# Letting the rows transform of the second layer follow seven tiles behind the first pointwise products, where it followed three behind

### Which function is being tuned?

```
x = x + L0(gn(x))     # deformable convolution
x = x + L1(gn(x))     # filter in the frequency domain
x = x + L2(gn(x))     # linear attention
x = x + L3(gn(x))     # depthwise and pointwise convolution
```

```
r  = relu(fc1 x); r = relu(conv r); routeing = softmax(fc2 mean(r))
s  = relu(conv3x3 x); spatial_routeing = softmax(fc2_3x3 mean(s))
xp = star_scale * square(relu(einsum('bhwc,mc->bhwm', x, w_pw1))) + star_bias
xf = rfft2(xp)
xs = irfft2(xf * einsum('bfc,hwf->bhwc', routeing, complex_weights))
out = xp * spatial_weight + xs          # spatial_weight from spatial_routeing
out = einsum('bhwm,dm->bhwd', out, w_pw2)
```

### Which lines change?

PE issues the rows transform of tile i - 7 in iteration i in place of tile i - 3, and ACT copies tile i - 8 in place of tile i - 4. All waits stand as they were, on the same semaphores and the same counts for a given tile; no instruction is added or taken away, and DVE, POOL and SP keep their lists.

```
+ROWS_BEHIND = 7
...
-            for i in range(TILES + 3):
+            for i in range(TILES + ROWS_BEHIND):
                 if i < TILES:
...
-                if i >= 3:
-                    n = i - 3
+                if i >= ROWS_BEHIND:
+                    n = i - ROWS_BEHIND
                     pe.wait_ge(s_xpd, n + 1)
...
-            for i in range(TILES + 4):
+            for i in range(TILES + ROWS_BEHIND + 1):
                 if i < TILES:
                     act.wait_ge(s_pw1, i + 1)
                     a.activation(xp[:, i, :], psum[:, i % 4, :], ACT.Relu).then_inc(s_pw1r, 1)
-                if i >= 4:
-                    n = i - 4
+                if i > ROWS_BEHIND:
+                    n = i - ROWS_BEHIND - 1
                     b, t = divmod(n, WT)
                     act.wait_ge(s_f1, n + 1)
```

### What did one profiled run look like?

The page is one execution under the profiler, slowest core; times in us unless marked ns, Lnnn a source line. Parts: engine busy times, 40 slices in busy tenths (PEclk is TensorE's granted clock), DMA queues, the critical chain, the costliest instruction groups (busy, mean ns, idle before and its releaser), DMA issues.

```text
span 758.5 us, 9182 instructions
## 1 busy us (share of the span) xinstructions
PE 681.3 (90%) x3590; PEld 374.5 (49%) x3590; DVE 557.5 (73%) x656; ACT 329.1 (43%) x488; POOL 342.3 (45%) x200
## 2 busy tenths in 40 slices
PE   3969999889999699997999998999699988988896
PEld 2755767779955464432214564444532334335332
DVE  5997989978669626521543244799999999994698
ACT  4725810010014143122552111689879959743262
POOL 6810039999806322000000002449998969930060
PEclk9989999999999899999998999999989999999999
DMA  5069300674007024626164002000000000000002
GB/s 197 1 93 144 43 0 1 104 114 115 1 1 266 10 102 173 243 85 247 70 207 168 1 0 87 1 1 1 0 2 1 2 0 1 1 1 1 14 1 111
DMA packets 37768, 49.53 MB, mean 65 GB/s; under 512 B 2644, under 2 KB 26004, under 8 KB 36396
## 3 DMA queue, kind: packets, MB, share of 16 engines
q1 hardware_dynamic: 37724, 48.94, 23.8%
HBM read 28.19 MB, written 10.49 MB: 51 GB/s over the span
## 4 chain that ended last, share of the span: by engine, by line
PE 51%; DVE 29%; POOL 8%; ACT 5%; issue 3%; DMA 2%; SPq 0%; DVEq 0%; POOLq 0%
DVE psum L434 13%; PE psum L866 6%; PE psum L938 5%; PE psum L1180 4%; PE psum L1051 4%; PE psum L1152 4%; POOL arena L2194 3%; PE psum L808 3%; PE psum L903 3%; PE psum L1014 2%; PE psum L1036 2%; POOL arena L2208 2%; PE psum L874 2%; PE psum L912 2%; PE psum L955 2%
## 5 line engine op out<-in xcount | busy, mean ns | idle before, releaser
L434 DVE SCALAR_TENSOR_TENSOR psum<-arena,psum 128x1024 f32<-128x1024 f32 x123 | 158.4, 1288 | 3.9
L2283 POOL TENSOR_TENSOR arena<-arena 128x1024 f32<-128x1024 f32 x76 | 151.2, 2025 | 11.4 <-ACT arena L2022 11.1
L866 PE MATMUL psum<-arena 128*128 128x128 f32 x800 | 92.8, 274 | 7.0 <-DVE arena L512 5.8
L2022 ACT ACTIVATE arena<-arena 128x1024 f32<-128x1024 f32 x80 | 92.1, 1184 | 8.3 <-POOL arena L2283 8.2
L512 DVE TENSOR_TENSOR arena<-arena,psum 128x2048 f32<-128x2048 f32 x37 | 82.0, 2280 | 15.6 <-PE psum L866 7.0
L866 PEld LDWEIGHTS psum<-arena 128*128 128x128 f32 x800 | 86.9, 140 | 13.3 <-DVE arena L512 10.7
L1152 PE MATMUL psum<-arena 64*64 64x512 f32 x648 | 79.8, 610 | 2.2 <-ACT arena L2064 1.8
L2242 POOL MEMSET arena<- 128x864 f32 x1 | 0.8, 837 | 173.0 <-DVE arena L1615 173.0
L512 POOL TENSOR_TENSOR arena<-arena 128x2048 f32<-128x2048 f32 x13 | 47.0, 3661 | 1.3 <-PE psum L866 1.2
L1152 PEld LDWEIGHTS psum<-arena 64*64 64x64 f32 x648 | 22.4, 132 | 46.1 <-issue 46.1
L1068 PE MATMUL psum<-arena 128*128 128x512 f32 x96 | 41.5, 593 | 1.0 <-ACT arena L1799 1.0
(11 more groups left out here) (257 smaller groups left out, 1246.3 us busy)
## 6 DMA issues: line engine op xcount, KB each, us to landing
arena<-fc_w_dram SPq DMA_DIRECT2D x10, 1024.0 KB, 9.4
bounce<-arena SPq DMA_DIRECT2D x32, 256.0 KB, 2.0
arena<-bounce SPq DMA_DIRECT2D x32, 256.0 KB, 4.8
arena<-arena SPq DMA_DIRECT2D x16, 480.0 KB
arena<-x_dram SPq DMA_DIRECT2D x4, 512.0 KB, 4.9
out_dram<-arena SPq DMA_DIRECT2D x3, 512.0 KB, 2.6
arena<-sp_w_dram SPq DMA_DIRECT2D x1, 1152.0 KB
arena<-arena SPq DMA_DIRECT2D x8, 140.0 KB
```

Of the source, the lines that this page charges most:

```text
L434: return eng.scalar_tensor_tensor(dst, tap_view(t, a, b), wt, filter_acc, ALU.mult, ALU.add)
L866: m = pe.matmul(psum[:, 4 * hf + xx // 4, xx % 4 * P:(xx % 4 + 1) * P], prods[n % NB][:, xx * P:(xx + 1) * P], ident, start=(first and xx ...
L2022: a.activation(tap_tmp(n).rearrange("p (y x) -> p y x", y=H), tap_view(t, tap, b), ACT.Copy, scale=col("dw2_w", t * K5 + tap)).then_inc(s_ ...
L2283: g.tensor_tensor(dst, dst, tap_tmp(n), ALU.add).then_inc(s_ta, 1)
```

### How fast was the old version?

| | |
|---|---|
| runs timed | 758.02, 759.10, 759.83 us; median 759.1 |
| profiled execution | span 758.5 us from its first to its last instruction; no other time of it is given |
| busy share | PE 90%, DVE 73%, POOL 45%, ACT 43% |
| granted PE clock, mean | 0.976 |
| chain that ended last, by engine | PE 51%, DVE 29%, POOL 8%, ACT 5%, issue 3%, DMA 2% |

### Faster or slower?

The kernel now needs 1.4% less time.

The changed kernel takes 749.53 us (median of 4 runs, 747.75 to 751.19), the kernel before 759.47 (758.02 to 761.06, the three runs shown and one more). The ratio is 0.986, with a 95% interval of 0.9833 to 0.9887. The time that was forecast is 749.9. The profiled execution has a span of 749.5 us, against 758.5 before.

The account below looks back on a forecast made before the run. PE's passes were taken to bound the loop's steady part, with PE waiting outside it for DVE and POOL. Savings of 6.1 + 1.74 + 1.39 = 9.2 us took 759.1 to 749.9 us, own range 748.6 to 751.6 (wider 745.5 to 754.5).

Parts of the forecast that it names:

- The bound and the start: Loop start: PE issues 32 first-product passes before the first rows product, covering the wait for tile 0; 6.1 us saved.
- The clock: After the loop's idle stretch: without idling the clock stays full, six passes take 2.58 us instead of 4.32; 1.74 us saved.
- the 9.2 us: Whole loop: summed saving of 6.1 at the start, 1.74 from the clock and 1.39 at the end.
- The end: Loop end: rows products cover tile 15's way through ACT, DVE and POOL, so PE needn't wait; 1.39 us saved.
- the low end of the bound: POOL's last tile beside DVE's eight column parts: takes 2.20 us and costs nothing; the high end would cost 1.6 us.
- The copies, their DMAs, and DVE: Around the loop's end: bunched copies and writes cost nothing; DVE reaches the convolution's first quarter 1.9 us late, at 298.8.
- the earliest bound of the prediction: Last eight tile writes at the loop's end: down some 5 us before 297.7 if they overlap.
- all of it should reach the end: Behind the loop: no transfer with a time of its own stands in the way, so the full 9.2 us reach the total.
- rival 2: Stage at 394.5 to 405.4: the half-clock stretch doesn't come, 5.1 us better, time about 744.8; chance 0.07.
- rivals 1 and 2: Half clock at 394.5 to 405.4 comes twice or lasts twice as long (about 755.0), or doesn't come (744.8); 0.07 each.
- rival 4: Wait for chunks, 347 to 363: clock falls and stays low through the frequency stage, time about 780; chance 0.02.
- the argument against them, three runs within 1.81 us: Half-clock stretch at 394.5 to 405.4: its coming and going would make 5.1 us, more than the runs' 1.81 us spread.

Follow-up runs that it names:

- the second profile of before: The kernel before the change profiled again without an edit; its loop took 52.0 us, against 50.5 in the first profile.
- The filler: Against the kernel before: same order, nine products with unused results issued in PE's idle stretch; 758.73 us, ratio 0.9959, loop 48.9 us.
- the two later comparisons: Second and third runs of the unedited changed kernel against the kernel before on the same chip: 750.24 us (ratio 0.9850) and 750.81 us (0.9863).
- The two kernels with half of the lead each: Against the kernel before: longer lead of the first products at the loop's start only, 755.62 us (loop 42.7); at its end only, 759.02 us (loop 49.1).
- five behind: The changed kernel with the rows transform five tiles behind instead of seven; 754.8 us, ratio 0.9897 to the kernel before, loop 45.8 us.
- six behind: The changed kernel with the rows transform six tiles behind instead of seven; 751.25 us, ratio 0.9848 to the kernel before, loop 42.3 us.

### Why was the prediction right?

**The bound and the start.** The step said that PE issues 32 passes from 245.54 to 259.30 and then finds tile 0 ready. The chain has the first rows product at 259.29.

**The clock.** No half clock in the loop, as said. The 1.74 us were one profile's size of a term that differs from run to run: eight passes from 258.80 took 6.74 us in the second profile of before, so 3.3 were lost there. The filler puts it at 1.6. So the 9.2 us are the saving against one profile of before; against the other it is 52.0 - 41.3 = 10.7. The medians differ by 9.9 us in the result and by 12.1 and 10.8 in the two later comparisons.

**The end.** The last first product was to end at 279.94 and the convolution to start at 286.82; the chain has 279.92 and 286.80. The two kernels with half of the lead each show that the term is separate, at 1.4 us.

**POOL.** It did slow down beside DVE (11.92 us for ten tiles, 0.77 alone), and PE had no gap at tiles 1 to 3. The last tile again took 2.19 us beside eight column parts: the low end of the bound, as taken, in every profile where it was looked up.

**The copies, their DMAs, and DVE.** The sixteenth write was issued by 287.8 and the chunk loads at 289.55, even sooner than the earliest bound of the prediction, some 5 us before 297.7. The prediction had the writes of the tiles overlap too little. DVE came to the first quarter of the convolution at 298.57 (298.8 expected).

**Behind the loop.** Here the step "all of it should reach the end" held only as a sum. The kernel before, first profile, has the frequency stage and the first products of line 1051 at

```profile
362.49 0.61 PE psum L1004 x2
...
413.21 7.14 PE psum L1051 x16
```

so from the start of the convolution (296.21 in the chain) it needs 66.3 us to the first and 50.7 more to the second. The changed kernel needs 68.8 and 47.1. It lost 2.5 (1.4 of it in the longer wait for the chunks; the rest goes with the half clock at 346 to 350) and got 3.6 back where 394 to 405 is at full clock, which was rival 2. From there to the end it lost 1.5; its stretch at 630 to 634, at a clock of 0.60 where before has 1.00 at that place, can account for up to 1.6. With 9.4 saved up to the convolution the span is 9.0 shorter.

These differences need not come from the change: the second profile of before needs 70.3 and 48.4 for the same two stretches, with 11.43 us in the wait for the chunks. So losses and gains of the clock, as in rivals 1 and 2, each given 0.07, both came in this very profile, and that they nearly cancelled was luck. The fall at 346 to 350 stands where rival 4 put it, but it ended after 4 us. As chances these were too small: the argument against them, three runs within 1.81 us, didn't hold for more runs. Eleven runs of before on one chip reached from 757.24 to 767.34 us.

**The scale.** I took the span of 758.5 to lie 0.6 under the median. An execution of 751.19 us has a span of 749.5, so about 1.7 lies around a span, and by that the profiled execution of before took some 760.2, not the median. The forecast used only the difference and wasn't hurt by it.

### What carries over to other kernels?

Where one engine issues two kinds of work in one order and one kind waits for a chain through three other engines, count how long the engine could go on with the other kind, tile by tile, against the time at which the chain first delivers; the lead stops paying when it covers that. Or bring the late engine's first instruction forward, which gave 7.8 of the 9.2 us in the loop here without a longer lead. Look in the same place for what the idle time costs behind it, since the slow passes after it were a fifth of the gain in the loop against one profile of before and nearly a third against the other, and measure such a change by the length of its stretch as well as by the whole time.

### What did the runs show of the hardware?

Each of these comes from single profiles. An idle time of PE of 2.5 us was followed by half clock; the clock was still 1.00 in the idle time itself and fell when passes ran again (five behind). After 0.81 us it didn't fall (six behind). In the idle stretch of 5.95 us of the kernel before it fell in the stretch itself (mean 0.71), in the second profile only near its end (0.94). Behind the loop, up to 410 us, half clock came within 342 to 364, within 390 to 410, at both or at neither (five behind: at neither; six behind: at both), in profiles whose order of work there is the same. The stretch from 394.5 to 405.4 at 0.53 came with PE busy in all of it, after a stretch at 1.00, in whose last 3.7 us PE was busy for 2.67. The changed kernel at the same place in its order, from 383.8 to 392.3, had PE busy for 6.75 of 8.50 us, and stayed at 1.00 there and behind it.
